# Forming each layer norm's negated mean and its variance plus epsilon on GpSimd and not on VectorE

### Which function is being tuned?

```python
def _layernorm(x, axis=-1, eps=1e-05):
    m = jnp.mean(x, axis=axis, keepdims=True)
    v = jnp.var(x, axis=axis, keepdims=True)
    return (x - m) / jnp.sqrt(v + eps)
...
    x = x + _layernorm(_L0_attn_ref(_layernorm(x, axis=-1), ...), axis=-1)
    x = x + _layernorm(_L0_ffn_ref(_layernorm(x, axis=-1), ...), axis=-1)
    return x
```

### Which lines change?

VectorE no longer adds epsilon to the variance and no longer negates the mean (two reductions over 1 and 2 columns, which read a third column that holds epsilon). It signals after its last aggregation. GpSimd reads mean and variance itself: one instruction adds epsilon, one multiplies the mean by -1, each on 128x4 numbers, ahead of the power. The power waits for the first, the product after it for the power and the second. The aggregations no longer signal one by one, and the memsets of the epsilon columns go.

```diff
@@ tiles (the same for mvO, mv2, mvG)
-        stA, mvA = sb("stA", [P, NQ, 6]), sb("mvA", [P, NQ, 3])
+        stA, mvA = sb("stA", [P, NQ, 6]), sb("mvA", [P, NQ, 2])
@@
-        LN_STEPS = 2 * NQ
+        LN_STEPS = NQ
@@ GpSimd
-            def scales(b, rs, nm, var_ready, pow_done, rs_ready):
+            def scales(b, mv, rs, nm, var_ready, pow_done, rs_ready):
                 if not live(b):
                     return
                 pool.wait_ge(var_ready, b + 1)
+                G.tensor_scalar(rs[:], mv[:, :, 1], EPS, None, ALU.add).then_inc(pow_done, 1)
+                G.tensor_scalar(nm[:], mv[:, :, 0], -1.0, None, ALU.mult).then_inc(pow_done, 1)
+                pool.wait_ge(pow_done, 3 * b + 1)
                 G.tensor_tensor(rs[:], rs[:], neg_half[:], ALU.pow).then_inc(pow_done, 1)
-                pool.wait_ge(pow_done, b + 1)
+                pool.wait_ge(pow_done, 3 * b + 3)
                 G.tensor_tensor(nm[:], nm[:], rs[:], ALU.mult).then_inc(rs_ready, 1)
@@ VectorE
-            def stats(b, src, st, mv, rs, nm, step, ready):
+            def stats(b, src, st, mv, step, ready):
                 for q in range(NQ):
                     V.bn_stats(st[:, q], src[:, q]).then_inc(step, 1)
                 dve.wait_ge(step, LN_STEPS * b + NQ)
                 V.memset(waited[:], 0.0).then_inc(waited_step, 1)
                 for q in range(NQ):
-                    V.bn_aggr(mv[:, q, 0:2], st[:, q]).then_inc(step, 1)
-                dve.wait_ge(step, LN_STEPS * b + 2 * NQ)
-                V.tensor_reduce(nm[:], mv[:, :, 0:1], AX.X, ALU.add, negate=True)
-                V.tensor_reduce(rs[:], mv[:, :, 1:3], AX.X, ALU.add).then_inc(ready, 1)
+                    last = V.bn_aggr(mv[:, q], st[:, q])
+                last.then_inc(ready, 1)
@@ VectorE, once
-            for mv in (mvA, mvO, mv2, mvG):
-                V.memset(mv[:, :, 2:3], EPS).then_inc(zeros_ready, 1)
```

More of the change, by code:

```diff
@@ L115, in layer_kernel @@
         o_sb = sb("o_sb", [P, NQ, DM])
-        stO, mvO = sb("stO", [P, NQ, 6]), sb("mvO", [P, NQ, 3])
+        stO, mvO = sb("stO", [P, NQ, 6]), sb("mvO", [P, NQ, 2])
         rsO, nmO = sb("rsO", [P, NQ]), sb("nmO", [P, NQ])
-        st2, mv2 = sb("st2", [P, NQ, 6]), sb("mv2", [P, NQ, 3])
+        st2, mv2 = sb("st2", [P, NQ, 6]), sb("mv2", [P, NQ, 2])
         rs2, nm2 = sb("rs2", [P, NQ]), sb("nm2", [P, NQ])
@@ L137, in layer_kernel @@
         act = sb("act", [P, AR, L])
-        stG, mvG = sb("stG", [P, NQ, 6]), sb("mvG", [P, NQ, 3])
+        stG, mvG = sb("stG", [P, NQ, 6]), sb("mvG", [P, NQ, 2])
         rsG, nmG = sb("rsG", [P, NQ]), sb("nmG", [P, NQ])
@@ L327, in scales @@
                 pool.wait_ge(var_ready, b + 1)
+                G.tensor_scalar(rs[:], mv[:, :, 1], EPS, None, ALU.add).then_inc(pow_done, 1)
+                G.tensor_scalar(nm[:], mv[:, :, 0], -1.0, None, ALU.mult).then_inc(pow_done, 1)
+                pool.wait_ge(pow_done, 3 * b + 1)
                 G.tensor_tensor(rs[:], rs[:], neg_half[:], ALU.pow).then_inc(pow_done, 1)
-                pool.wait_ge(pow_done, b + 1)
+                pool.wait_ge(pow_done, 3 * b + 3)
                 G.tensor_tensor(nm[:], nm[:], rs[:], ALU.mult).then_inc(rs_ready, 1)
             def scales_x(b):
-                scales(b, rsA, nmA, varA_ready, powA_done, rsA_ready)
+                scales(b, mvA, rsA, nmA, varA_ready, powA_done, rsA_ready)
             def scales_o(b):
-                scales(b, rsO, nmO, varO_ready, powO_done, rsO_ready)
+                scales(b, mvO, rsO, nmO, varO_ready, powO_done, rsO_ready)
             def scales_x1(b):
-                scales(b, rs2, nm2, var2_ready, pow2_done, rs2_ready)
+                scales(b, mv2, rs2, nm2, var2_ready, pow2_done, rs2_ready)
             def scales_f(b):
-                scales(b, rsG, nmG, varG_ready, powG_done, rsG_ready)
+                scales(b, mvG, rsG, nmG, varG_ready, powG_done, rsG_ready)
             def add_relu(b, h):
@@ L697, in stats_x @@
                     dve.wait_ge(xn_ready, b)
-                stats(b, xln, stA, mvA, rsA, nmA, lnA_step, varA_ready)
+                stats(b, xln, stA, mvA, lnA_step, varA_ready)
                 if b == 0:
@@ L724, in stats_o @@
                 dve.wait_ge(o_ps, b + 1)
-                stats(b, o_of, stO, mvO, rsO, nmO, lnO_step, varO_ready)
+                stats(b, o_of, stO, mvO, lnO_step, varO_ready)
             def stats_x1(b):
@@ L730, in stats_x1 @@
                 dve.wait_ge(x1_ready, b + 1)
-                stats(b, x1[:, b % 2], st2, mv2, rs2, nm2, ln2_step, var2_ready)
+                stats(b, x1[:, b % 2], st2, mv2, ln2_step, var2_ready)
             def stats_f(b):
@@ L736, in stats_f @@
                 dve.wait_ge(down_done, TILES * (b + 1))
-                stats(b, f_ps, stG, mvG, rsG, nmG, lnG_step, varG_ready)
+                stats(b, f_ps, stG, mvG, lnG_step, varG_ready)
             def make_dt(b, h):
```

### What does the profiler show before the change?

One profiled execution on the slowest core, in us unless ns is written; L12 is line 12 of the kernel. 1 busy time (PEld: TensorE's weight loads), 2 busy tenths in 40 slices (PEclk: granted clock), 3 DMA queues, 4 the chain that ended last, 5 costly groups with the idle time before them and its releaser, 6 DMA issues.

```text
span 693.7 us, 10564 instructions
## 1 busy us (share of the span) xinstructions
PE 589.6 (85%) x3486; PEld 460.5 (66%) x3486; DVE 607.9 (88%) x1106; ACT 564.9 (81%) x822; POOL 586.5 (85%) x401
## 2 busy tenths in 40 slices
PE   7379675889998899979998889989997987889895
PEld 4155554458766777658866777667765876678684
DVE  2879798899999999999999999999999999995522
ACT  2488584899999999999899999999999999873521
POOL 1199987879899999999999999999998999974353
PEclk9669797899999999999999999999999997999998
DMA  8641640147020732037021712067003910010000
GB/s 249 251 179 76 262 182 13 63 145 300 1 76 6 292 149 69 26 141 300 1 91 66 319 61 91 5 226 291 2 4 107 355 56 0 2 31 1 15 1 16
DMA packets 28422, 78.41 MB, mean 113 GB/s; under 512 B 4144, under 2 KB 19664, under 8 KB 20176
## 3 DMA queue, kind: packets, MB, share of 16 engines
q1 hardware_dynamic: 28368, 77.74, 30.0%
HBM read 75.11 MB, written 2.62 MB: 112 GB/s over the span
## 4 chain that ended last, share of the span: by engine, by line
DVE 37%; PE 21%; ACT 19%; issue 15%; POOL 3%; DMA 2%; SPq 2%; DVEq 0%; ACTq 0%; POOLq 0%
DVE s_ps L759 12%; ACT L445 7%; DVE hb L759 6%; DVE hb L768 5%; PE f_ps L1171 5%; ACT s_ps L531 5%; DVE act L854 3%; PE y_ps L1072 3%; PE misc_bank L991 2%; PE misc_bank L1015 2%; ACT silu_g L598 2%; PE g_ps L1122 2%; PE u_ps L1122 1%; PE g_ps L1124 1%; DMA c_all<-bc_dram 1%
## 5 line engine op out<-in xcount | busy, mean ns | idle before, releaser
L367 POOL TENSOR_TENSOR hb<-u,b_all 128x1024 f32<-128x1024 f32 x128 | 302.0, 2374 | 0.1
L759 DVE TENSOR_TENSOR_SCAN s_ps<-s_ps,hb 128x512 f32<-128x512 f32 x176 | 211.0, 1216 | 5.4 <-POOL hb L367 5.2
L445 ACT ACT_TABLE_LOAD x149 | 191.2, 1283 | 3.4 <-PEq L1287 0.8
L531 ACT ACTIVATE s_ps<-dt,a_neg 128x512 f32<-128x512 f32 x256 | 169.3, 684 | 23.6 <-DVE hb L768 17.3
L1072 PE MATMUL y_ps<-ident,hb 128*128 128x128 f32 x1024 | 147.6, 280 | 17.3 <-DVE hb L768 16.2
L1072 PEld LDWEIGHTS y_ps<-ident,hb 128*128 128x128 f32 x1024 | 121.5, 144 | 45.0 <-DVE hb L768 29.6
L385 POOL TENSOR_TENSOR act<-act,w_feat 128x512 f32<-128x512 f32 x88 | 112.9, 1284 | 27.3 <-DVE act L854 27.3
L768 DVE TENSOR_TENSOR hb<-s_ps,c_all 128x512 f32<-128x512 f32 x176 | 119.3, 682 | 3.7 <-DMA c_all<-bc_dram 0.8
L376 POOL TENSOR_TENSOR hb<-hb,c_all 128x512 f32<-128x512 f32 x80 | 102.5, 1281 | 18.2 <-DVE hb L759 14.3
L759 DVE TENSOR_TENSOR_SCAN hb<-s_ps,hb 128x512 f32<-128x512 f32 x80 | 97.2, 1215 | 10.0 <-ACT s_ps L531 10.0
L598 ACT ACTIVATE silu_g<-g_ps 128x512 f32<-128x512 f32 (+1 forms) x112 | 66.8, 596 | 42.3 <-PE g_ps L1124 41.6
(11 more groups left out here) (135 smaller groups left out, 894.2 us busy)
## 6 DMA issues: line engine op xcount, KB each, us to landing
c_all<-bc_dram SPq DMA_DIRECT2D x32, 1024.0 KB, 5.6
b_all<-bc_dram SPq DMA_DIRECT2D x32, 1024.0 KB, 7.9
xln<-in_L_attn_x_dram SPq DMA_DIRECT2D x8, 256.0 KB, 2.8
x<-in_L_attn_x_dram SPq DMA_DIRECT2D x8, 256.0 KB, 2.7
out_dram<-y_out SPq DMA_DIRECT2D x8, 256.0 KB, 6.8
c_all<-in_L_ffn_wg_dram SPq DMA_DIRECT2D x1, 704.0 KB, 4.9
c_all<-in_L_ffn_wu_dram SPq DMA_DIRECT2D x1, 704.0 KB, 6.2
w_down<-in_L_ffn_wd_dram SPq DMA_DIRECT2D x1, 704.0 KB, 5.3
```

The source lines that it names most:

```text
L367: G.tensor_tensor(hb[:, n % SLOTS:n % SLOTS + 2], u[:, h].unsqueeze(1).broadcast_to([P, 2, L]), b_all[:, s:s + 2], ALU.mult).then_inc(bu_r ...
L445: A.preload_act_table_set(name)
L531: A.activation(s_ps[:, n % BANKS], dt[:, h], ACT.Exp, scale=a_neg[:, h, s:s + 1]).then_inc(dA_ready, 1)
L759: V.tensor_tensor_scan(h_of, s_ps[:, n % BANKS], hb[:, n % SLOTS], 0.0, ALU.mult, ALU.add).then_inc(scan_done, 1)
```

### What were the times without the change?

| | before |
|---|---|
| time, median of 3 (lowest to highest) | 695.24 us (694.36 to 696.37) |
| profiled execution, its own time | 695.42 us |
| its span | 693.7 us |
| VectorE (DVE) busy | 607.9 us, 88% |
| GpSimd (POOL) busy | 586.5 us, 85% |
| ScalarE (ACT) busy | 564.9 us, 81% |
| TensorE (PE) busy | 589.6 us, 85% |
| the chain that ended last: DVE, PE, ACT, issue, POOL | 37%, 21%, 19%, 15%, 3% |

### Faster or slower?

Run time went up by 1.4%.

The kernel after takes 704.60 us (median of 4 runs, 703.02 to 705.46), beside 694.80 us for the kernel before on the same chip. The ratio is 1.0141, with a 95% interval of 1.0107 to 1.0174: slower by 1.4%, not faster. The profiled execution took 704.34 us and its span is 702.6 us.

What follows compares the result with a forecast made beforehand. VectorE was taken to set the pace, GpSimd just behind. About 4.1 us saved over seven and a half steady batches, 0.4 paid in first batches and tail: 695.2 - 4.1 + 0.4 = 691.5 us, range 688.0 to 697.0.

Steps and rivals of the forecast that it cites:

- VectorE would lose 0.25 us a norm: After each norm's last aggregations VectorE's next instruction starts 0.25 us sooner; without the output norm, 0.75 us a batch.
- GpSimd would gain 0.30 to 0.35 us a norm: Two four-column instructions ahead of each norm's power add 1.2 to 1.4 us a batch to GpSimd, occupied about 74.4 us.
- The wait of 1.18 us at the output norm: GpSimd's free time, about 2.4 us a batch, is mostly waiting for VectorE, 1.18 us at the attention output's norm.
- the spacing of 0.15 us: GpSimd's existing four-column instruction took 0.20 us and let the next start after 0.15; basis for pricing the new two.
- "Perhaps 0.2 us" a batch: In steady batches, nearly full GpSimd and ScalarE take back perhaps 0.2 of the 0.75 us VectorE saves.
- The norm's own path would be 0.1 us longer: In each norm rs and nm come about 0.1 us later; first batches and tail pay under 0.5 us in all.
- The rival named: GpSimd's waits stay and its 1.3 us a batch lengthen the period: 705 us; slower by over 0.3% got 0.15.

### Why was the prediction wrong?

It forecast 691.5 us, 0.5% faster. Measured were 704.6 us, 1.4% slower. The main cause: the two small instructions cost GpSimd about twice what was reckoned, GpSimd had no room for that, and the experts' output norm (G), on which ScalarE and TensorE wait, came late. With GpSimd's two instructions added alone and VectorE left as it was, the kernel took 706.38 us against 694.28.

- **VectorE would lose 0.25 us a norm, 1.0 us a batch, of which the output norm's 0.25 would not count: right.** In three of the four norms VectorE's next instruction starts 0.20 us after the third-last aggregation and not 0.46 us; at the output norm it starts after 0.38, right behind the SiLU that it reads. With only this part made (epsilon and sign left out, nothing added on GpSimd) the kernel took 688.19 us, 6.1 us less than before, and a steady batch 0.70 us less (74.83 for 75.53), where 0.75 had been reckoned. So the gain was real, and all of it and 10 us more were spent elsewhere.
- **GpSimd would gain 0.30 to 0.35 us a norm, 1.2 to 1.4 a batch: mis-sized, by half.** Where GpSimd does not wait, a norm takes it 0.64 us longer (3.59 to 4.23 us, start to start). Over a batch, its list without waits grew from 75.53 - 2.03 = 73.5 us (waits of 0.23, 0.70, 0.55 and 0.55 us taken off) to 76.10 - 0.4 = 75.7 us, which is 2.2 us a batch or 0.55 us a norm. (The wait of 1.18 us at the output norm, which the prediction took for one of the steady batch, ends the slower batch ahead of it.) The prediction took the spacing of 0.15 us that a small product ahead of a large one shows; here the first small instruction is followed after 0.31 us, and it also starts 0.16 us later behind the large one than the power did. The Trainium skill, in "Perfetto Trace Analysis", section "GPSIMD Engine Instruction", advises timing GpSimd by the start-to-start spacing and not by the reported span. The traces agree: the spans of the two sum to 0.46 us and the spacing shows 0.64 where GpSimd does not wait.
- **"Perhaps 0.2 us" a batch would be taken back by GpSimd and ScalarE: this step failed.** It treated a nearly full engine as a small tax. With the reckoned 1.3 us GpSimd's list would have been 73.5 + 1.3 = 74.8 us, just what VectorE's relief alone reached. At 75.7 us it is longer than the whole period of before, 75.53 us, so no gain could be left whatever VectorE did. With the G norm's scales one place earlier in the list, GpSimd waits for nothing in most steady batches, and they take 75.86 us: that is GpSimd's pace. Over seven and a half batches its 0.33 us above before make 2.5 us, an estimate, of the 2.8 us that this kernel is slower than before.
- **The norm's own path would be 0.1 us longer: low.** From the first of the last three aggregations to the power it went from 0.62 to 0.88 us, 0.26 longer. VectorE's addition after the output norm does wait for it, as forecast: it starts 0.82 us after the product ahead of it (351.43 - 350.61), where 0.60 is the spacing without a wait. That is 0.2 us of VectorE's time a batch.
- **What the prediction did not have at all** is the G norm. In a batch that took 78.50 us, GpSimd reached it 1.5 us after its aggregates. ScalarE, in its fixed order, waited 1.07 us for the bias and held a SiLU back. TensorE idled 2.11 us, and its granted clock was near 0.5 for about 4 us, twice in the batch. A batch with the clock at 1.00 throughout took 76.10 us. Moving the G norm's scales ahead of one 1.28 us product took the kernel from 704.60 to 697.09 us, so 7.5 of the 9.8 us go with the lateness at this one place. Twelve useless transposes in TensorE's pause gave 3.7 us back with ScalarE waiting as long as in the whole change, so about half of the 7.5 is the clock. In "TensorE: Matmul & The Clock Gate", section "What's actually happening", the Trainium skill says that the clock drops to 1.2 GHz after the engine has been idle; the stretch from 304 to 308 us, at 0.55 and 0.60 of full speed behind the 2.11 us pause, agrees.
- **The rival named, GpSimd's waits kept and its time added (705 us), came within 0.4 us of the result by luck.** It added 1.3 us a batch where 2.2 were measured. GpSimd's waits did not stay: in the batch with the clock at 1.00 they shrank from 2.0 to 0.4 us, and in the long ones they are 2.7 us, but 1.9 of these are new waits for VectorE's products behind the second slow stretch. And the same instructions in another order cost 7.5 us less.

What stays open is why the clock falls in some batches and not in others. TensorE's longest wait for a SiLU was 2.1 us in the three long batches and 1.6 us in the one of 76.10 us. But in the batch of 77.36 us the second such pause, 2.05 us up to 468.96, left the clock at 1.00; with GpSimd's two instructions alone, pauses of 1.8 us at the same place left it at full in one batch and were followed by 0.79 and 0.50 in the next; and one batch of the kernel before fell to a mean of 0.98 with waits like its neighbours'. So the length of the pause alone does not decide it. The first batch, while the pipeline fills, also differed by up to 3 us between traces, and no run isolated that.

### What carries over to other kernels?

When work is to move from the fullest engine to the next one, compare the receiver's list without its waits, plus the new work, with the period of before: here 73.5 + 2.2 us against 75.53 leaves no gain. Price small GpSimd instructions by the start-to-start growth of the whole sequence, not by one spacing. Then ask which engine waits, in its fixed order, on what the receiver makes at the end of the longest stretch without a wait, and how much slack stands there (0.4 us here).

### What did the runs show of the hardware that was not expected?

- A TensorE pause of 2.11 us was followed by about 4 us at a granted clock of 0.55 and 0.60, and another of 2.05 us left it at 1.00. In the kernel before the longest pause for a SiLU in a steady batch was 0.8 us.
- Two four-column GpSimd instructions of 0.23 us each lengthen the sequence by 0.64 us where GpSimd does not wait. The power -1/2 on 128x4 numbers takes 1.0 us in either kernel, and GpSimd's large products keep their mean time (2374 and 2375 ns over 128 of them).
